# Four graph layers on one core: neighbour lists by a search for ones, with counts from the conversion

## Chip, cores and metric

One core of one Trainium2 chip runs the whole program. The metric is the device time of one execution in microseconds, lower is better; a time is the median of several runs.

## What is computed

`x` is 2048 x 128 in float32, `adj` a 2048 x 2048 matrix of zeros and ones in which each entry is one with a chance of 0.000976562, so that a row has about two ones. Four layers follow, each as `x = x + layer(relu(layernorm(x)), adj)`:

```python
# layer 0: attention over the neighbours, 4 heads of 32
e = leaky_relu(logit_parent[:, None, :] + logit_child[None, :, :], 0.2)
att = softmax(where(adj[..., None] > 0, e, NEG_BIG), axis=1);  einsum('njh,jhf->nhf', att, wh)
# layer 1: mean over the columns' ones
matmul(adj.T, X) * inv_deg[:, None]
# layer 2: three terms of a Chebyshev sum, T1 = adj @ x, T2 = 2 (adj @ T1) - x
T0 @ W[0].T + T1 @ W[1].T + T2 @ W[2].T
# layer 3: den = exp(leaky_relu(s_row[:, None] + s_col[None, :], 0.01)), num = adj @ den
adj @ ((where(num != 0, den / num, 0)) @ XW)
```

## The kernel before

The nodes lie in T = 16 tiles of P = 128 rows. SyncE loads `adj` tile by tile, ACT converts it to bfloat16 (`convert`, L749 to L752) into `A`, raises `a_ready`, and PE transposes each tile (`turn_tile`, L1032); DVE evacuates one half of a transposed tile (`first_half`, L1531), ACT the other, into `AT`. Each engine has one queue, in program order, and all waits are semaphores written out by hand. On DVE `then` waits for the instruction it has just issued.

**The neighbour lists.** Layer 3 needs, for each row, the columns of its ones (at most KM = 8). The kernel before multiplies a tile of `A` by a row of numbers 1 to 2048 (`keys`, giving `M`) and takes the eight largest of each row with one MAX8 (`neighbours`, L1605, into `top8`). Ten of the sixteen tiles are done in the loop L1609 to L1616 over `first_half(6)` to `first_half(15)`: POOL multiplies the first six (L577), DVE the next four itself (L1603). The last six are multiplied by POOL and searched by DVE behind the fourth split of layer 1 (L652 and L1773), with an `iota` for a second row of numbers (L650) ahead.

**Layer 0** (`choose(..., 0, ...)`, path `by_slots`): DVE builds one-hot matrices `G` (L1722, L1725), PE gathers with them (`gather`, L1152), ACT copies the results, DVE forms the weights (`slot_weights`, L1730), PE multiplies (`slot_output`, L1171); two `G` are in flight. POOL has prepared the split table `whp` in L588 to L608, after it had multiplied its six tiles of keys.

**Layer 1**: ACT writes `h1`, DVE splits it into three bfloat16 pieces (`split`, L1483, `pieces_ready`). PE (`first_product`, L1199) multiplies twelve of the sixteen blocks for the first six output tiles, waits for the fourth pieces, ends these tiles and goes on to tile 7; then it needs the first group's `h2` from DVE's `layer1(0)` (L1777) before `turn2(0)` and tiles 8 to 15. `layer1(q)` waits for the group's four copied tiles.

**Layer 2** is two passes of sixteen tiles, each of sixteen float32r products of 256 columns (`wide_rest`, L1234, product at L1222). Their left operands `Ar` are copied by POOL (even tiles, L646) and ACT (odd tiles, L875). ACT copies the results into two buffers `accs`, which DVE frees by `join_wide` (L1499). `first_pieces` gives PE the pieces of pass 1, the loop L1886 to L1895 those of pass 2.

**The list arithmetic** on DVE lies in layer 2: `lists` (L1808) splits the numbers into a high and a low part, PE counts with them behind tile 6 of pass 1 (`prefix`, L1302), `positions` (L1826) orders the rows and builds `Q` and `W`, PE permutes behind tile 13 (`permuted`, L1317), DVE takes up the result in `ordered`, and PE turns it at L1334 between the passes. `turned_rows` then starts two DMAs, whose result `picks` (L1879) compares between `layer2(0)` and `layer2(1)`. `lh_ready`, `perm_ready`, `ind_ready` and `prefix_bank` are the semaphores of these steps.

Of the kernel before, what the change touches and what calls it, by code (L numbers as in the profile page):

```python
# [26 lines left out]
BF16 = mybir.dt.bfloat16  # L27
F16 = mybir.dt.float16
# [5 lines left out]
P = 128  # L34
N = 2048
# [33 lines left out]
EARLY_LISTS = 10  # L69
OWN_KEYS = 6  # L70
# [8 lines left out]
def gnn_stack(nc, x, adj, w0, att0, w2, w3, a3, out):  # L79
    ctx = ExitStack()  # L80
    with ctx:
# [49 lines left out]
        M0 = [at(f"M0_{b}", B + 32 + 4 * b, [P, N], F16) for b in range(2)]  # L131
        key0 = at("key0", B + 43, [P, N], F16)
# [41 lines left out]

        M1 = [at(f"M1_{b}", 172 + 4 * b, [P, N], F16) for b in range(2)]
        key1 = at("key1", 180, [P, N], F16)

        Q = at("Q", 188, [P, T, P], BF16)
        W = at("W", 192, [P, T, PAIRS, 2], BF16)
        hi8 = at("hi8", 192, [P, T, KM])  # L180
        lo8 = at("lo8", 192.5, [P, T, KM])
        G16 = at("G16", 195.375, [P, T * KM, T], BF16)
        I9 = at("I9", 199.375, [P, T, KS], BF16)
        C9 = at("C9", 199.6875, [P, T, KS])
        D9 = at("D9", 200.3125, [P, T, KS - 1])
        E9 = at("E9", 200.875, [P, T, KS - 1], BF16)
        loT = at("loT", 200.875, [PAIRS, P], BF16)
        pos = at("pos", 201.15625, [P, T])
        ph = at("ph", 201.21875, [P, T])
        pl = at("pl", 201.28125, [P, T], BF16)  # L190
        n9 = at("n9", 201.3125, [P, KS])
        cnt = at("cnt", 201.375, [P, 1])
        cs = at("cs", 201.40625, [P, 1])
        over8 = at("over8", 201.4375, [P, KM])
# [5 lines left out]
        L9 = at("L9", 203.0625, [P, T, KM + 1, 2], BF16)  # L200
        mask = at("mask", 200.3125, [P, T, ET], BF16)
        tri2 = at("tri2", 212.125, [P, P], BF16)
# [41 lines left out]
        top8 = const("top8", [P, T, KM])  # L244
# [5 lines left out]
        cdeg = const("cdeg", [P, T])  # L250
# [25 lines left out]
        cmax = nc.alloc_sbuf_tensor_at("cmax", [P, T, H], F32, offset=int(top[0]))  # L276
        xwc = [const(f"xwc_{b}", [P, D]) for b in range(2)]
# [253 lines left out]
        def _(pool):  # L531
# [35 lines left out]
            for k in range(KM):  # L567
                nc.gpsimd.memset(lim[:, k:k + 1], float(P * sum(c > k for c in KCAP))).then_inc(keys_ready, 1)

            rstd_of(0)  # L570

            def keys(it, ring, key):

# [1522 lines left out]
```

## Time and profile before

| | us |
|---|---|
| median of 3 runs | 599.41 (596.18 to 604.35) |
| the profiled execution | 602.81 |
| its span, first to last instruction | 601.1 |
| PE busy | 438.6 (73%) |
| DVE busy | 450.2 (75%) |
| ACT busy | 241.7 (40%) |
| POOL busy | 171.6 (29%) |

Starts in the trace are counted from the first instruction. The stages, by the timeline: the opening with conversions and transposes ends at 87 us, layer 0 at 216 us, layer 1's product runs to 291 us, layer 2 to 402 us, layer 3 to the end. In a timeline's row the bracket is the idle time of the engine just before it and what released it; PEld is the load of weights, DVEq the sequencer of DVE, and a busy PE is modelled.

### The profile page before, as it was taken

The numbers are of one execution on the slowest core, as the hardware profiler recorded it, in microseconds if no ns is written. First come the engines' busy times: TensorE is split into PE (matmuls) and PEld (weight loads), VectorE is DVE, ScalarE is ACT, GpSimd is POOL, SyncE is SP. The second block draws the span as 40 slices with busy tenths as digits, with TensorE's granted clock in tenths as the row PEclk, the third lists the DMA queues.
The fourth block names the chain that finished last, engine by engine and source line by source line (L and its number), as shares of the span: only waits on it lengthen the run. The fifth ranks groups of instructions, "written<-read, shape, count | busy, mean of one in ns | idle before, by whom it ended". The sixth has DMA issues, their size and how long they took to land.

```text
span 601.1 us, 10109 instructions
## 1 busy us (share of the span) xinstructions
PE 438.6 (73%) x3981; PEld 397.3 (66%) x3981; DVE 450.2 (75%) x857; ACT 241.7 (40%) x321; POOL 171.6 (29%) x123
## 2 busy tenths in 40 slices
PE   0687526799999997349799787851598776445996
PEld 0677516799999864125489687731597776445996
DVE  2878885989999868674659968537879999996111
ACT  2579600121111411002555276330244858664563
POOL 2346992001010027810236344213551000000151
PEclk9996557898989868759979799875698978776999
DMA  7788003343334000000000030006540000000011
GB/s 282 312 315 305 17 3 111 114 149 109 105 105 130 28 1 0 0 1 1 0 1 2 2 119 2 0 3 210 177 141 2 0 2 1 0 0 1 1 36 35
DMA packets 13025, 42.39 MB, mean 71 GB/s; under 512 B 1263, under 2 KB 4271, under 8 KB 10799
## 3 DMA queue, kind: packets, MB, share of 16 engines
q1 hardware_dynamic: 9839, 33.28, 15.5%
q0 software_dynamic: 2160, 7.87, 4.3%
q10 hardware_dynamic: 976, 0.59, 0.4%
q8 instruction: 30, 0.49, 0.3%
q14 instruction: 20, 0.16, 0.1%
HBM read 32.24 MB, written 9.48 MB: 69 GB/s over the span
## 4 chain that ended last, share of the span: by engine, by line
PE 43%; DVE 39%; issue 8%; POOL 5%; ACT 3%; DMA 1%; ACTq 0%; DVEq 0%; POOLq 0%
PE bank L1222 10%; PE bank L1160 9%; PE bank L1179 6%; DVE Fl L2025 5%; DVE Fl L2036 5%; PE bank L1195 4%; DVE Fl L2028 4%; POOL M L577 4%; PE bank L1412 3%; PE bank L1162 3%; DVE Fl L2021 2%; PE bank L1402 2%; DVE top L1607 2%; DMA a3B<-in_L_gnn_a 1%; DVE stats L1465 1%
## 5 line engine op out<-in xcount | busy, mean ns | idle before, releaser
L1222 PE MATMUL bank<-pcs,Ar 128*128 128x256 f32 x768 | 99.3, 291 | 7.2 <-DVEq L1497 5.3
L1222 PEld LDWEIGHTS bank<-pcs,Ar 128*128 128x128 f32 x768 | 96.1, 198 | 9.9 <-DVEq L1497 5.9
L646 POOL CAST Ar<-AT 128x2048 fp32r<-128x2048 bf16 x24 | 51.2, 2142 | 171.9 <-PE bank L1222 158.6
L1402 PE MATMUL bank<-ident,Fl 128*128 128x128 f32 x240 | 44.0, 318 | 51.8 <-DVE Fl L2036 51.8
L1160 PE MATMUL bank<-whp,G 128*128 128x136 bf16 x768 | 69.4, 237 | 9.2 <-DVE G L1722 5.2
L1412 PE MATMUL bank<-XW,aT 128*128 128x128 f32 x480 | 72.4, 302 | 0.6
L1402 PEld LDWEIGHTS bank<-ident,Fl 128*128 128x128 f32 x240 | 34.5, 168 | 54.0 <-DVE Fl L2036 54.0
L1412 PEld LDWEIGHTS bank<-XW,aT 128*128 128x128 f32 x480 | 67.0, 217 | 2.0 <-issue 1.7
L1160 PEld LDWEIGHTS bank<-whp,G 128*128 128x128 bf16 x768 | 60.6, 106 | 9.9 <-issue 5.7
L1739 DVE SCALAR_TENSOR_TENSOR zc<-rows,wc,ATc 128x128 f32<-128x128 f32 (+1 forms) x192 | 53.5, 349 | 11.0 <-ACT ATc L827 7.6
L1162 PE MATMUL bank<-AT,G 128*128 (+1 forms) x256 | 59.3, 232 | 0.0
L577 POOL TENSOR_TENSOR M<-A,key 128x2048 f16<-128x2048 bf16 x12 | 49.0, 4111 | 25.8 <-ACT A L752 14.2
L1003 ACT ACTIVATE aT<-bank 128x512 f32<-128x512 f32 x60 | 34.7, 595 | 49.5 <-PE bank L1402 49.5
L1195 PE MATMUL bank<-pcs,A 128*128 128x385 bf16 x256 | 49.8, 361 | 3.3 <-DVEq L1490 3.3
L1179 PE MATMUL bank<-wc,zc 128*128 128x33 f32 x384 | 48.4, 286 | 1.6 <-ACT Oc L834 1.6
L550 POOL TENSOR_TENSOR rstd<-var,power 128x4 f32<-128x4 f32 x8 | 11.3, 1410 | 130.9 <-DVE var L1470 130.9
L1179 PEld LDWEIGHTS bank<-wc,zc 128*128 128x128 f32 x384 | 47.3, 203 | 1.8 <-issue 1.8
L875 ACT CAST Ar<-AT 128x2048 fp32r<-128x2048 bf16 x24 | 45.6, 1908 | 0.0
L1607 DVE MAX8 top<-M 128x8 f32<-128x2048 f16 x16 | 36.6, 2292 | 11.4 <-POOL M L577 11.1
L1195 PEld LDWEIGHTS bank<-pcs,A 128*128 128x128 bf16 x256 | 27.4, 107 | 25.5 <-issue 7.7
L1039 PE MATMUL bank<-identb,A 128*128 128x128 bf16 x256 | 24.4, 271 | 26.6 <-ACT A L752 15.0
L825 ACT COPY wc<-bank 128x408 f32<-128x408 f32 x16 | 8.0, 498 | 84.7 <-PE bank L1162 84.7
(255 smaller groups left out, 753.6 us busy)
## 6 DMA issues: line engine op xcount, KB each, us to landing
a<-in_adj SPq DMA_DIRECT2D x16, 1024.0 KB, 6.7
at_rows<-AT SPq DMA_DIRECT2D x16, 512.0 KB, 4.4
rows<-tau SPq DMA_DIRECT2D x16, 256.0 KB, 3.6
OH<-lo_rows SPq DMA_DIRECT2D x1, 1728.0 KB, 7.1
out<-X SPq DMA_DIRECT2D x4, 256.0 KB, 2.2
AT<-at_rows,idx POOLq DMA_INDIRECT x15, 5.1
W<-in_L_gnn_W ACTq DMA_DIRECT2D x1, 192.0 KB, 6.3
attB<-in_L_gnn_att_weight ACTq DMA_DIRECT2D x1, 128.0 KB, 5.0
```

Source lines behind the costliest of these rows:

```text
L577: nc.gpsimd.tensor_tensor(ring[it % 2][:, :], A[:, it, :], key[:, :], ALU.mult).then_inc(m_ready, 1)
L646: nc.gpsimd.tensor_copy(Ar[t % 4][:, :, :], AT[:, :, t * P:t * P + P]).then_inc(ar_even, 1)
L875: nc.scalar.copy(Ar[t % 4][:, :, :], AT[:, :, t * P:t * P + P]).then_inc(ar_odd, 1)
L1160: nc.tensor.matmul(bank[b % 2][:, WC * c:WC * c + WC], G[b % 2][:, jt, :], whp[:, jt, k, :], start=jt == first and k == 0, stop=jt == end ...
L1162: last = nc.tensor.matmul(bank[2 + b % 2][:, P * c:P * c + P], G[b % 2][:, jt, :], AT[:, jt, bass.ds(it * P, P)], start=jt == first, stop= ...
L1179: last = nc.tensor.matmul(bank[7][:, F1 * h:F1 * h + F1], zc[b][:, c, h, :], wc[b][:, c, F1 * h:F1 * h + F1], start=c == 0, stop=c == NC - 1)
L1195: last = nc.tensor.matmul(bank[b][:, 0:PC], A[:, kt, t * P:t * P + P], pcs[:, kt, 0:PC], start=kt == 0, stop=kt == T - 1)
L1222: last = nc.tensor.matmul(bank[WIDE[number][t % 3]][:, 0:2 * D], Ar[t % 4][:, kt, :], pieces[:, kt, :], start=kt == 0, stop=kt == T - 1)
L1402: last = nc.tensor.transpose(bank[c][:, P * k:P * k + P], Fl[n % 3][:, BANK * c + P * k:BANK * c + P * k + P], ident[:, :])
L1412: last = nc.tensor.matmul(bank[4 + n % 2][:, 0:D], aT[n % 2][:, BANK * c + P * k:BANK * c + P * k + P], XW[:, 4 * c + k, 0:D], start=c == ...
L1607: nc.vector.max(out=top8[:, it, :], in_=ring[it % 2][:, :]).then_inc(top_ready, 1)
L1739: last = nc.vector.scalar_tensor_tensor(zc[b][ps, c, h, :], rows[b % 2][ps, P * h:P * h + P], wc[b][ps, c, H * F1 + h:H * F1 + h + 1], ATc ...
```

## The change

`convert` lets ACT's conversion sum each row as it goes, so `rdeg` holds each row's number of ones. For a tile, DVE makes eight needles, one for each k below the row's count and zero elsewhere, and MAX_INDEX returns the columns at which the needles are found in the tile of `A` itself, one after the other; `near` holds them as integers. The products with the rows of numbers, POOL's and DVE's, and both `iota` of 2048 numbers are gone. Ten searches stand in the loop as before, the other six behind the second one-hot matrix ahead of layer 0's branch. `lists` reads high and low part by shift and mask; it stands behind `layer1(1)`, `positions` behind `layer1(2)`, `permutation` (`Q`, and `W` for the rows) between the last two `first_pieces`, and `placed` (the rest of `W`) behind them. `prefix` on PE stands behind tile 10 of layer 1's product, ACT copies its result, `permuted` stands behind tile 4 and `turned_lists` behind tile 9 of pass 1. `ordered` and `turned_rows` come one and two groups after the first, and `picks` ahead of `layer2(0)`. Buffers `Q` and `W` move to where `A` was.

```diff
-            def keys(it, ring, key):
-                pool.wait_ge(a_ready, it + 1)
-                if it >= 2:
-                    pool.wait_ge(top_ready, it - 1)
-                nc.gpsimd.tensor_tensor(ring[it % 2][:, :], A[:, it, :], key[:, :], ALU.mult).then_inc(m_ready, 1)
...
-            for it in range(OWN_KEYS):
-                keys(it, M0, key0)
...
-            for it in range(EARLY_LISTS, T):
-                keys(it, M1, key1)
...
-                nc.scalar.copy(A[:, it, :], a32[it % 4][:, :]).then_inc(a_ready, 1)
+                nc.scalar.activation(A[:, it, :], a32[it % 4][:, :], ACT.Copy,
+                                     accum_out=rdeg[:, it:it + 1]).then_inc(a_ready, 1)
...
+                    if t == PREFIX:
+                        act.wait_ge(prefix_bank, 1)
+                        nc.scalar.copy(CN[:, :], bank[6][:, 0:T * KS + KS]).then_inc(cn_copied, 1)
...
+                    if t == PREFIX:
+                        prefix()
...
             def permuted():
+                pe.wait_ge(proj_ready, T)
                 pe.wait_ge(perm_ready, 1)
...
-            wide_rest(pcs2, 1, 3, between={6: prefix, 13: permuted})
+            def turned_lists():
+                pe.wait_ge(lh_ready, 1)
+                nc.tensor.transpose(bank[5][0:PAIRS, 0:P], LH[:, :, 0], ident[:, :]).then_inc(lo_bank, 1)
+            wide_rest(pcs2, 1, 3, between={4: permuted, 9: turned_lists})
...
-                then(nc.vector.tensor_tensor(ring[it % 2][:, :], A[:, it, :], key[:, :], ALU.mult))
-            def neighbours(it, ring):
-                nc.vector.max(out=top8[:, it, :], in_=ring[it % 2][:, :]).then_inc(top_ready, 1)
+                then(nc.vector.tensor_scalar(needle[it % 2][:, :], krow[:, :], rdeg[:, it:it + 1], None, ALU.is_lt))
+                nc.vector.max_index(out=near[:, it, :], in_max=needle[it % 2][:, :],
+                                    in_values=A[:, it, :]).then_inc(near_ready, 1)
...
-                if it - 6 < OWN_KEYS:
-                    dve.wait_ge(m_ready, it - 6 + 1)
-                else:
-                    dve.wait_ge(top_ready, it - 6 - 1)
-                    keys(it - 6, M0, key0)
-                neighbours(it - 6, M0)
+                if it - 6 < FOUND_FIRST:
+                    neighbours(it - 6)
...
             one_hot(1, 1)
+            for it in range(FOUND_FIRST, FOUND_SECOND):
+                neighbours(it)
             choose(dve, 0, *counted(by_slots, over_all))
...
-            for it in range(EARLY_LISTS, T):
-                dve.wait_ge(m_ready, OWN_KEYS + it - EARLY_LISTS + 1)
-                neighbours(it, M1)
...
-                then(nc.vector.tensor_copy(cdeg[:, gq], dg))
...
-                then(nc.vector.tensor_tensor(G16[:, :, :], flat.unsqueeze(2).to_broadcast([P, T * KM, T]),
-                                             thr[:, :].unsqueeze(1).to_broadcast([P, T * KM, T]), ALU.is_ge))
-                then(nc.vector.tensor_reduce(hi8[:, :, :].rearrange("p i k -> p (i k)"), G16[:, :, :], AX_X, ALU.add))
...
+                then(nc.vector.tensor_scalar(low8[:, :, :], near[:, :, :], P - 1, None, ALU.bitwise_and))
+                then(nc.vector.tensor_scalar(high8[:, :, :], near[:, :, :], 7, None, ALU.logical_shift_right))
...
-                dve.wait_ge(prefix_bank, 2)
-                then(nc.vector.tensor_copy(C9[:, :, :].rearrange("p i k -> p (i k)"), bank[4][:, 0:T * KS]))
-                then(nc.vector.tensor_copy(n9[:, :], bank[5][:, 0:KS]))
+                dve.wait_ge(cn_copied, 1)
...
+            for q in range(NG - 2):
+                layer1(q)
...
             lists()
+            layer1(NG - 2)
+            first_pieces(0)
+            positions()
+            layer1(NG - 1)
+            first_pieces(NG - 2)
+            permutation()
+            first_pieces(NG - 1)
+            placed()
             for q in range(NG):
                 if q == 1:
-                    positions()
-                if q == NG - 1:
                     ordered()
+                if q == 2:
+                    turned_rows()
...
-            turned_rows()
-            layer2(0)
+            high_rows()
+            within_lists()
             picks()
-            for q in range(1, NG):
+            for q in range(NG):
                 layer2(q)
```

The order of DVE in the loop over the last tiles, before, where it forms its own keys (`M`, products L1603) and searches them (`top`, L1607):

```order
L1534 COPY AT<-bank 128x8x128
L1538 TENSOR_SCALAR some<-bank 128x16
L1603 TENSOR_TENSOR M_0_106<-A,key_108 128x2048
L1607 MAX top_223<-M_0_106 128x8
L1534 COPY AT<-bank 128x8x128
```

and now, with the needles (L1596) and the search of `A` (L1597):

```order
L1527 COPY AT<-bank 128x8x128
L1531 TENSOR_SCALAR some<-bank 128x16
L1596 TENSOR_SCALAR needle_249<-krow,rdeg 128x8
L1597 MAX_INDEX near<-needle_249,A 128x8
L1527 COPY AT<-bank 128x8x128
```

A product of 2048 elements has given way to one of eight, in every round. On DVE at the branch into layer 0, before:

```order
L1722 TENSOR_TENSOR G_91<-iota,slotb 128x1664
L1725 TENSOR_TENSOR G_91<-iota,slotb 128x384
L1722 TENSOR_TENSOR G_92<-iota,slotb 128x1664
L1725 TENSOR_TENSOR G_92<-iota,slotb 128x384
L427 TENSOR_LOAD dense
```

and now (two of the six searches stand here, the other four follow in the same form):

```order
L1710 TENSOR_TENSOR G_92<-iota,slotb 128x1664
L1713 TENSOR_TENSOR G_92<-iota,slotb 128x384
L1596 TENSOR_SCALAR needle_249<-krow,rdeg 128x8
L1597 MAX_INDEX near<-needle_249,A 128x8
L1596 TENSOR_SCALAR needle_250<-krow,rdeg 128x8
L1597 MAX_INDEX near<-needle_250,A 128x8
```

Six needles and six searches have come between the one-hot matrices and the branch. On DVE from the split of the fourth group into layer 1, before:

```order
L1488 CAST pcs<-rest 128x4x128
L1489 TENSOR_TENSOR pcs<-rest,pcs 128x4x128
L1607 MAX top_223<-M_0_162 128x8
L1607 MAX top_223<-M_1_163 128x8
L1607 MAX top_223<-M_0_162 128x8
L1607 MAX top_223<-M_1_163 128x8
L1607 MAX top_223<-M_0_162 128x8
L1607 MAX top_223<-M_1_163 128x8
L1781 COPY cdeg<-accs_115 128x4
L1782 TENSOR_SCALAR inv<-accs_115 128x4
```

and now:

```order
L1481 CAST pcs<-rest 128x4x128
L1482 TENSOR_TENSOR pcs<-rest,pcs 128x4x128
L1770 TENSOR_SCALAR inv<-accs_112 128x4
L1771 TENSOR_TENSOR deg<-accs_112,inv 128x4
L1772 RECIPROCAL deg<-deg 128x4
```

The six searches are gone from between the split and `layer1(0)`, and so is the copy `cdeg`.

## Rows read from the trace of the kernel before

**Rows 1.** The chain that ended last, in order of time: start us, us, what
```profile
28.57 3.81 DVE W L1568
...
224.71 4.43 DVE rest L1487
229.17 4.17 DVE pcs L1488
```

**Rows 2.** Timeline of POOL: start us, us, engine line op names xcount [idle before]
```profile
28.16 8.13 POOL L577 TENSOR_TENSOR M<-A,key 128x2048 f16<-128x2048 bf16 x2 [7.89 <-issue]
...
70.14 1.51 POOL L603 CAST whp<-rest 128x544 bf16<-128x544 f32 x1
...
224.40 8.64 POOL L577 TENSOR_TENSOR M<-A,key 128x2048 f16<-128x2048 bf16 x2
```

**Rows 3.** Timeline of DVE, the loop over the last tiles and what follows
```profile
47.39 0.69 DVE L1534 COPY AT<-bank 128x1024 bf16<-128x1024 bf16 x1
47.99 0.16 DVE L1538 TENSOR_SCALAR some<-bank 128x16 bf16<-128x16 f32 x1
48.08 2.28 DVE L1607 MAX8 top<-M 128x8 f32<-128x2048 f16 x1
50.28 0.67 DVE L1534 COPY AT<-bank 128x1024 bf16<-128x1024 bf16 x1
...
83.10 1.23 DVE L1603 TENSOR_TENSOR M<-A,key 128x2048 f16<-128x2048 bf16 x1
...
86.58 0.26 DVE L1619 COPY tauT<-bank 64x128 f32<-64x128 f32 x1
...
102.74 3.36 DVE L1739 SCALAR_TENSOR_TENSOR zc<-rows,wc,ATc 128x128 f32<-128x128 f32 x12 [6.52 <-ACT ATc L827]
```

**Rows 4.** Timeline of DVE, the fourth split, layer 1 and the last pieces
```profile
213.18 0.69 DVE L1487 TENSOR_TENSOR rest<-h,pcs 128x512 f32<-128x512 f32 x1
213.91 0.43 DVE L1488 CAST pcs<-rest 128x512 bf16<-128x512 f32 x1
...
254.97 0.15 DVE L1781 COPY cdeg<-accs 128x4 f32<-128x4 f32 x1
...
262.94 0.43 DVE L1514 TENSOR_SCALAR h<-h 128x512 f32<-128x512 f32 x1
...
291.74 1.43 DVE L1781 COPY cdeg<-accs 128x4 f32<-128x4 f32 x1 [3.86 <-ACT accs L858]
...
309.90 0.43 DVE L1495 CAST pcs<-ys 128x512 fp32r<-128x512 f32 x1 [5.37 <-ACT ys L910]
```

**Rows 5.** Timeline of PE, the opening, layer 1 and layer 2
```profile
32.42 2.73 PE L1063 MATMUL bank<-W,hT 128*128 128x136 f32 x18 [2.43 <-DVE W L1568]
...
234.16 11.08 PE L1195 MATMUL bank<-pcs,A 128*128 128x385 bf16 x56 [3.28 <-DVEq L1490]
263.48 1.11 PE L1260 MATMUL bank<-ident,h 128*128 128x128 f32 x4 [18.23 <-DVEq L1515]
264.38 13.23 PE L1195 MATMUL bank<-pcs,A 128*128 128x385 bf16 x64
...
280.47 10.72 PE L1195 MATMUL bank<-pcs,A 128*128 128x385 bf16 x64
...
308.89 11.35 PE L1222 MATMUL bank<-pcs,Ar 128*128 128x256 f32 x92
...
321.24 12.94 PE L1222 MATMUL bank<-pcs,Ar 128*128 128x256 f32 x112
338.60 1.62 PE L1321 MATMUL bank<-W,Q 128*128 128x108 bf16 x16 [4.42 <-DVEq L1854]
340.00 6.08 PE L1222 MATMUL bank<-pcs,Ar 128*128 128x256 f32 x32
...
377.80 0.65 PE L1260 MATMUL bank<-ident,h 128*128 128x128 f32 x4 [3.60 <-DVEq L1515]
```

**Rows 6.** Timeline of ACT: small activation, conversions with a copy between, copy of layer 1
```profile
50.43 0.25 ACT L779 ACTIVATE vcol<-WX 128x64 f32<-128x64 f32 x1
...
54.47 1.91 ACT L752 CAST A<-a 128x2048 bf16<-128x2048 f32 x1
...
57.18 1.92 ACT L752 CAST A<-a 128x2048 bf16<-128x2048 f32 x1
...
238.42 0.48 ACT L858 COPY accs<-bank 128x385 f32<-128x385 f32 x1 [0.81 <-PE bank L1195]
```

More of the change, by code:

```diff
@@ L172, in gnn_stack @@
         s3 = at("s3", 192, [P, GT, D])
[L175 to L186, printed above, removed]
-        loT = at("loT", 200.875, [PAIRS, P], BF16)
[L188 to L194, printed above, removed]
+        Q = at("Q", 48, [P, T, P], BF16)
+        W = at("W", 52, [P, T, PAIRS, 2], BF16)
+        I9 = at("I9", 206.5, [P, T, KS], BF16)
+        CN = at("CN", 206.8125, [P, T * KS + KS])
+        C9 = CN[:, 0:T * KS].rearrange("p (i k) -> p i k", k=KS)
+        n9 = CN[:, T * KS:T * KS + KS]
+        D9 = at("D9", 207.5, [P, T, KS - 1])
+        E9 = at("E9", 208.0625, [P, T, KS - 1], BF16)
+        mask = at("mask", 207.5, [P, T, ET], BF16)
+        pos = at("pos", 208.34375, [P, T])
+        ph = at("ph", 208.40625, [P, T])
+        pl = at("pl", 208.46875, [P, T], BF16)
+        low8 = at("low8", 207.5, [P, T, KM], U32)
+        high8 = at("high8", 208, [P, T, KM], U32)
+        deg8 = at("deg8", 208.0625, [P, 1])
+        over8 = at("over8", 208.09375, [P, KM])
+        loT = at("loT", 200.875, [PAIRS, P], BF16)
         LH = at("LH", 201.5, [P, PAIRS, 2])
@@ L249, in gnn_stack @@
         lim = const("lim", [P, KM])
-        cdeg = const("cdeg", [P, T])
         bad = const("bad", [P, 1])
@@ L276, in gnn_stack @@
         cmax = nc.alloc_sbuf_tensor_at("cmax", [P, T, H], F32, offset=int(top[0]))
+        L9 = nc.alloc_sbuf_tensor_at("L9", [P, T, KM + 1, 2], BF16, offset=int(top[0]))
+        tri2 = nc.alloc_sbuf_tensor_at("tri2", [P, P], BF16, offset=int(top[0]) + 576)
+        needle = [nc.alloc_sbuf_tensor_at(f"needle_{b}", [P, KM], BF16, offset=int(top[0]) + 832 + 32 * b) for b in range(2)]
         xwc = [const(f"xwc_{b}", [P, D]) for b in range(2)]
@@ L1197, in first_part, with prefix @@
                 return last
+            def prefix():
+                pe.wait_ge(tri_ready, 1)
+                pe.wait_ge(ind_ready, 1)
+                flat = I9[:, :, :].rearrange("p i k -> p (i k)")
+                ranks9 = bank[6][:, 0:T * KS].rearrange("p (i k) -> p i k", k=KS)
+                nc.tensor.matmul(bank[6][:, 0:T * KS], tri2[:, :], flat, start=True, stop=False)
+                for it in range(T - 1):
+                    nc.tensor.matmul(ranks9[:, it + 1:T, :], onesb[:, :],
+                                     I9[:, it:it + 1, :].to_broadcast([P, T - 1 - it, KS]), start=False, stop=False)
+                nc.tensor.matmul(bank[6][:, 0:T * KS], zeros[:, :], flat, start=False, stop=True)
+                for it in range(T):
+                    last = nc.tensor.matmul(bank[6][:, T * KS:T * KS + KS], onesb[:, :], I9[:, it, :], start=it == 0, stop=it == T - 1)
+                last.then_inc(prefix_bank, 1)
             def first_product(turn, project):
```

83 lines of the change are left out of this document (32 added, 51 removed).

## Prediction

> **What bounds the kernel now.** I read the busy times first: PE and DVE are busy for about three quarters of the span each, neither for all of it, so the time is made of handovers between the two. So next came the chain that ended last in order of time, and in it the instructions that are far longer than their like. There are three of these on DVE: a subtraction of 128x128 elements that takes 3.81, and in the fourth split of layer 1 a subtraction of 4.43 and a cast of 4.17 [rows 1]. The first three splits do the same two in 0.69 and 0.43 [rows 4]. Each time POOL is in one of its products for the lists, two of which start at 28.16 and two at 224.40 [rows 2]; a stretched instruction ends when the product does. Then I read PE's timeline for its idle time between 20 and 402 us: 2.43 on the first stretched instruction, 3.28 on the fourth split, 18.23 on the group h of layer 1, which stands behind the six searches, 4.42 on the permutation in pass 1 of layer 2, 3.60 on h of layer 2's second group, which stands behind picks [rows 5]. The change touches the work behind each of these five waits. Layer 3 from 402 on is untouched and I leave it at its old length. What is new is the search itself, of which the trace of before has no instance; its price decides the sign.
>
> **The price of a search.** The nearest row is MAX8 over the same 2048 elements of a row: 2.28, and 2.20 from its start to the next instruction's [rows 3]. Both read one stream and give eight results. From below, DVE's own product of a bfloat16 tile, which handles elements faster, takes 1.23 [rows 3]; from above, two passes (needles by halves, or a first pass to clear) would be 4.6 and three 6.9. I take 2.3 and 0.1 for loading eight needles, since MAX8 is the row closest in form; and 0.2 for making them, by the 0.16 of the small comparison in the loop with the wait behind it [rows 3]. In the DVE microarchitecture reference of the Trainium skill, the section on the match hardware describes the search as a load of eight needles and one stream that is compared with all eight at once. By that rule the two and three passes would not occur and the sum below would stand as it is; no row here shows it.
>
> **The opening: -2.4.** POOL no longer multiplies at 28 us, so the stretched subtraction falls to well below a microsecond, and PE's products of layer 0, which waited 2.43 for it [rows 5], start when PE is free. Beyond 2.43 nothing is gained, as PE's own queue is next. ACT's conversions now carry a sum. Bounds per conversion are 0 and the 0.25 of ACT's small activation [rows 6], if reading the sum is an instruction of its own. I take 0.1. ACT does a conversion and a copy in 2.71 [rows 6], so a tile costs it at most 2.96, less than DVE's round below: hidden there.
>
> **The loop of ten searches: -5.2.** Before, it lasts from 47.39 to 86.58, 39.2 in all or 3.9 a round [rows 3], set by POOL's product (two take 8.13 [rows 2]) or by DVE's own. Now a round is 0.60 and 0.09 for the copy and the comparison (47.39 to 48.08), 0.2 for the needles, 0.1 and 2.2 for the search: 3.2. POOL starts its tables `whp` some 16 us earlier, since the four products just ahead of them (twice 8.13 [rows 2]) are gone, and is then busy beside seven or eight rounds. The needles are made by a small instruction that may be held up by it, as the 4-element copy at 291.74 was, 1.43 instead of 0.15 [rows 4]. Bounds are 0 and 1.3 per round; I take 0.25, since a POOL instruction here is about 1 to 1.5 long [rows 2] and DVE's turn comes at any point of it. Ten rounds of 3.2 and 2 for this are 34.0. The SBUF page of the Trainium skill (State Buffer, on the shared port pair) has it as a lock held for the whole instruction, whoever comes first. The three stretched instructions of the trace agree, 4.43 against 0.69. That rule speaks against this part: by it each needle could wait out a whole cast of POOL, 1.51, which in eight rounds would be 12 and not 2. The tables themselves stay ahead of the gather: they start earlier by 16, the gather by the 7.6 of this part and the last.
>
> **The six searches ahead of layer 0: +8.8.** They stand between the second one-hot and the first weights. Each costs 2.55 (0.2, 0.1, 2.25), together 15.3. DVE was idle there for 6.52 anyway, until PE had gathered and ACT had copied [rows 3]; that idle time covers 6.5. PE gets on with two gathers meanwhile and then waits for the third one-hot matrix, which stands behind the first weights; from there layer 0 runs at PE's own pace, so nothing is regained before its end. Opening, loop and searches make +1.2 at the end of layer 0.
>
> **Layer 1: -21.1 up to its first group, then nothing.** With POOL idle, the two instructions of the fourth split lose 3.7 each, and the pieces are ready 7.5 earlier, near 226.6 in the old count. PE is busy with the heads of six tiles until 230.9 (234.16 less 3.28), so the wait of 3.28 is gone and PE is next. It ends a tile's last four products in 0.67 (64 in 10.72 [rows 5]), so tile 3 is done at 233.6 and copied at 234.1. layer1(0) took from 254.97 to 263.37 [rows 4], 8.4, less 0.2 for the copy cdeg: h is there at 242.3 instead of 263.4. PE has reached tile 7's end at 240.3 and waits 2, not 18.23. Its next product starts at 242.4 instead of 263.48: 21.1 less. Of this the six searches and their waits for POOL are the largest part. Behind it PE does tiles 8 to 15 as before, and prefix in addition, 1.1 (between the rows at 308.89 and 321.24 it took that in pass 1). The first four tiles took 13.23 after the long wait and the next four 10.72 [rows 5]: after 18 us without work PE ran at the lower clock level for a while. After 2 us it may not. I set 1.1 of those 2.5 against the prefix, 0 in sum, bounds -1.4 and +1.1. The needed indicator `I9` is ready within 1 us of PE's arrival at the end of tile 10. lists (2 to 3 us, since near needs only a shift and a mask) and positions (3) lie where DVE waits for tile 11 and tile 15. Between the last two first_pieces DVE was idle 5.37 for ACT's projections [rows 4]; permutation, one comparison of 2048 elements like MAX8's 2.28 and two of 240 and 480, I estimate at 3.4 to 5. If that cover is short, PE waits for the rest.
>
> **The end of layer 1: -0.5.** cdeg at 291.74 took 1.43 beside POOL's copy; its place may be taken by the next instruction, so I count a third of it.
>
> **Layer 2, pass 1: -6.2.** From 308.89 to 346.08 PE needed 37.2 for 236 wide products (92, 112 and 32 [rows 5]). The list work is now ahead, so the wait of 4.42 is gone, the lower clock behind it (32 in 6.08, where 92 took 11.35) and the prefix. 236 at 0.1234 are 29.1, the permutation 1.6, the turned lists 0.3: 31.0. ACT's and POOL's copies of `Ar` and the two result buffers have to keep up; they did in the stretch of 92. Bounds are -4.4 and -7.
>
> **Layer 2, pass 2: -4.5.** The comparison of picks leaves the place between its first two groups and stands in front, where DVE has time between its last pieces and the first four tiles of the pass (36 and 16 products at 0.12 and a load of ACT's table), over 6 us; the DMAs for it start about three tile groups earlier. The wait of 3.60 at 377.80 goes [rows 5], and about 1 for the lower clock behind it. The first group may still meet POOL's copies. Bounds -2 and -6.
>
> **Sum.** 1.2 - 21.1 + 0 - 0.5 - 6.2 - 4.5 = -31.1. The profiled execution took 602.81, with a span of 601.1; by its own count the changed kernel would take 571.7. The median of the runs before is 599.41, so I predict 568.
>
> **Rivals.** (1) The search takes two passes, 4.6: 2.3 more for each of sixteen, all on DVE's path once the loop is bound by DVE, +36.8: 605, no change that can be told. For it: a search must clear, compare and give out; against it: MAX8 gives out eight results within its 2.28. (2) The slower side: the search takes three passes or more, 6.9 each, 73.6 more, in the loop and ahead of layer 0: 642. The gain is used up from 4.3 per search, and over 2% is lost from 5.0. Against it: the same. (3) POOL is not what stretches the three instructions. Then the first pieces come at 234.1, tile 3 is copied at 238.9 [rows 6], h comes at 247.1, which is 4.8 later, and the opening keeps its 2.4: 575.5. For it only that the trace shows times and no port; against it, the coincidence in all three. (4) Layer 2 gives nothing: permutation and placed hold up the last pieces, `Ar` or the buffers become the limit, or the clock is lower in a denser stretch: 10.7 back, 579. (5) The conversion with a sum is slow, say 1.2 more: ACT's pace of 3.9 sets the loop, 10 times 0.5: 573.
>
> **Chances.** Forecast 0.62, (1) 0.06, (2) 0.05, (3) 0.07, (4) 0.12, (5) 0.08. About 2% can be told from no change for this kernel, that is below 587.4 or above 611.4. Faster: 0.62 + 0.07 + 0.12 + 0.08 = 0.89; the same 0.06; slower 0.05. The forecast's own bounds are 560 (the search near the 1.23 of the product would save 6.4 ahead of layer 0, and some 2 in the loop, where ACT is next) and 577; with (3) to (5) the range is 560 to 582, which leaves out (1) and (2).
>
> **What would show it.** Right: a search of 2.2 to 2.4; the loop's rounds near 3.4; the subtraction of the opening below 0.5; rest and pcs of the fourth split at 0.69 and 0.43; PE's wait at its first product on h in layer 1 near 2; no wait for perm_ready in pass 1 and none of 3.6 in pass 2; DVE's first weights of layer 0 starting 1 later than at 102.74. Wrong: a search over 4; needles of 1 us or more, round after round; a wait of PE for the last pieces; wide products slower than 0.123.

## The result and the profile after

The changed kernel takes 570.8 us (median of 4 runs, 568.0 to 571.6) against 601.6 for the kernel before beside it (4 runs, 596.2 to 604.4): ratio 0.949, 95% interval 0.941 to 0.957, faster. Later runs of the same kernel give 568.7 (`control`) and 567.5 (`control_again`), ratios 0.948 and 0.943. One execution of `lists_late` (579.0), one of `spread` (581.3, at a granted clock of 0.77 against 0.86 and 0.87) and one of the kernel before beside `control_again` (605.3) count as slow, and the medians and ratios given leave them out. The first profiled execution took 571.59 with a span of 569.8.

PE is now busy for 423.8 us of the span (74%) and DVE for 431.4 (76%). First the opening and the loop on DVE's timeline (start us, us, instruction, idle time before it), which answer to [rows 3]:

```profile
13.38 0.29 DVE L1545 TENSOR_TENSOR w0a<-W,attB 128x128 f32<-128x128 f32 x1 [13.38 <-DMA a3B<-in_L_gnn_a]
...
31.20 0.29 DVE L1561 TENSOR_TENSOR W<-W 128x128 f32<-128x128 f32 x1
...
47.18 0.69 DVE L1527 COPY AT<-bank 128x1024 bf16<-128x1024 bf16 x1
47.78 0.16 DVE L1531 TENSOR_SCALAR some<-bank 128x16 bf16<-128x16 f32 x1
47.87 0.22 DVE L1596 TENSOR_SCALAR needle<-krow,rdeg 128x8 bf16<-128x8 f32 x1
48.12 0.09 DVE L1597 MATCH_VALUE_LOAD near<-needle,A 128x8 bf16 x1
48.20 2.28 DVE L1597 FIND_INDEX8 near<-needle,A 128x8 uint32<-128x2048 bf16 x1
50.40 0.67 DVE L1527 COPY AT<-bank 128x1024 bf16<-128x1024 bf16 x1
...
60.79 1.10 DVE L1596 TENSOR_SCALAR needle<-krow,rdeg 128x8 bf16<-128x8 f32 x1
...
81.19 0.27 DVE L1607 COPY tauT<-bank 64x128 f32<-64x128 f32 x1
...
102.68 2.28 DVE L1597 FIND_INDEX8 near<-needle,A 128x8 uint32<-128x2048 bf16 x1
106.47 3.36 DVE L1727 SCALAR_TENSOR_TENSOR zc<-rows,wc,ATc 128x128 f32<-128x128 f32 x12 [1.50 <-issue]
```

The search exists now and has its price: needles 0.22, their load 0.09, the search 2.28, 2.53 from one to the next. The subtraction of the opening takes 0.29 instead of 3.8 [rows 1]. A round of the loop takes 3.2, the loop 34.0 (47.18 to 81.19) instead of 39.2. Two needles in it take 1.10 and 1.09. The first weights of layer 0 start at 106.47; the 1.50 ahead of them ended on nothing that another engine did ("issue"). In program order only semaphore waits that were long met and DVE's own branch into layer 0 stand there, so I put the time down to the branch; no run takes the branch out. The loop starts only 0.2 earlier than in [rows 3] because in this one execution the load of the weights landed 2.8 late: DVE's first instruction is at 13.38, at 10.59 in the execution of before.

Then the fourth split and layer 1 on DVE, for [rows 4]:

```profile
229.26 0.69 DVE L1480 TENSOR_TENSOR rest<-h,pcs 128x512 f32<-128x512 f32 x1
229.99 0.43 DVE L1481 CAST pcs<-rest 128x512 bf16<-128x512 f32 x1
...
237.30 0.17 DVE L1770 TENSOR_SCALAR inv<-accs 128x4 f32<-128x4 f32 x1 [6.16 <-ACT accs L840]
...
259.56 0.17 DVE L1770 TENSOR_SCALAR inv<-accs 128x4 f32<-128x4 f32 x1 [2.95 <-ACT accs L840]
```

and layer 1 and 2 on PE, for [rows 5]:

```profile
245.69 0.66 PE L1262 MATMUL bank<-ident,h 128*128 128x128 f32 x4 [2.34 <-DVEq L1508]
246.18 8.08 PE L1180 MATMUL bank<-pcs,A 128*128 128x385 bf16 x48
254.98 0.23 PE L1190 MATMUL bank<-I,tri 128*128 128x160 bf16 x1 [0.71 <-DVEq L1797]
...
298.28 0.94 PE L1311 MATMUL bank<-W,Q 128*128 128x108 bf16 x16 [0.36 <-DVEq L1838]
299.03 9.33 PE L1224 MATMUL bank<-pcs,Ar 128*128 128x256 f32 x80
...
308.23 12.56 PE L1224 MATMUL bank<-pcs,Ar 128*128 128x256 f32 x108
323.04 14.18 PE L1224 MATMUL bank<-pcs,Ar 128*128 128x256 f32 x116 [2.25 <-ACT Ar L860]
...
348.42 0.66 PE L1262 MATMUL bank<-ident,h 128*128 128x128 f32 x4 [1.61 <-DVEq L1508]
```

PE waits 2.34 for the first group of h (18.23 before), 0.71 for the indicator, 0.36 for the permutation (4.42 before) and 1.61 instead of 3.60 in pass 2 [rows 5]. On DVE a new wait shows: 6.16 for ACT's copies of PE's results ahead of `layer1(0)`. At the next one, ahead of `layer1(2)`, it waited 6.23 before and waits 2.95 now, since `lists` has moved into it. Time ahead of those two places is free on DVE.

### The profile page after: what moved, and what is told of

It is laid out like the page before. It is cut to its first block, busy times and chain, and to the rows that moved or that the text cites. A ratio compares the mean times of both kernels' runs of the same rounds, so it can differ in the third digit from the quotient of the medians.

```text
span 569.8 us, 10121 instructions
## 1 busy us (share of the span) xinstructions
PE 423.8 (74%) x3981; PEld 387.3 (68%) x3981; DVE 431.4 (76%) x877; ACT 243.0 (43%) x338; POOL 113.2 (20%) x110
## 4 chain that ended last, share of the span: by engine, by line
PE 44%; DVE 42%; issue 6%; ACT 3%; DMA 2%; POOL 2%; ACTq 0%; DVEq 0%; POOLq 0%
PE bank L1224 13%; PE bank L1145 7%; DVE near L1597 6%; DVE Fl L2027 6%; PE bank L1164 5%; PE bank L1180 5%; DVE Fl L2038 5%; DVE Fl L2030 4%; PE bank L1405 3%; DVE Fl L2023 3%; PE bank L1395 2%; PE bank L1147 2%; DMA a3B<-in_L_gnn_a 2%; DVE zc L1727 2%; DVE stats L1458 1%
## 5 line engine op out<-in xcount | busy, mean ns | idle before, releaser
L1224 PE MATMUL bank<-pcs,Ar 128*128 128x256 f32 x768 | 95.8, 286 | 7.4 <-DVEq L1490 4.1
L1224 PEld LDWEIGHTS bank<-pcs,Ar 128*128 128x128 f32 x768 | 93.3, 193 | 9.2 <-DVEq L1490 4.5
L1145 PE MATMUL bank<-whp,G 128*128 128x136 bf16 x768 | 67.5, 233 | 21.0 <-DVE G L1713 21.0
L634 POOL CAST Ar<-AT 128x2048 fp32r<-128x2048 bf16 x24 | 49.1, 2054 | 168.0 <-PE bank L1224 154.3
L1145 PEld LDWEIGHTS bank<-whp,G 128*128 128x128 bf16 x768 | 59.2, 105 | 21.9 <-DVE G L1713 13.7
L1395 PEld LDWEIGHTS bank<-ident,Fl 128*128 128x128 f32 x240 | 33.8, 165 | 53.1 <-DVE Fl L2038 53.1
L1180 PE MATMUL bank<-pcs,A 128*128 128x385 bf16 x256 | 44.3, 333 | 0.0
L1024 PEld LDWEIGHTS bank<-identb,A 128*128 128x128 bf16 x256 | 20.6, 121 | 26.3 <-issue 18.8
L1180 PEld LDWEIGHTS bank<-pcs,A 128*128 128x128 bf16 x256 | 25.5, 100 | 18.1 <-issue 1.8
L2038 DVE SCALAR_TENSOR_TENSOR Fl<-ZB,zti,Fl 128x2048 f32<-128x2048 f32 x15 | 36.8, 2456 | 0.3
```

The source lines that it names most:

```text
L634: nc.gpsimd.tensor_copy(Ar[t % 4][:, :, :], AT[:, :, t * P:t * P + P]).then_inc(ar_even, 1)
L1024: last = nc.tensor.transpose(bankb[2 * (it % 2) + grp][:, P * k:P * k + P], A[:, it, P * jt:P * jt + P], identb[:, :])
L1145: nc.tensor.matmul(bank[b % 2][:, WC * c:WC * c + WC], G[b % 2][:, jt, :], whp[:, jt, k, :], start=jt == first and k == 0, stop=jt == end ...
L1180: last = nc.tensor.matmul(bank[b][:, 0:PC], A[:, kt, t * P:t * P + P], pcs[:, kt, 0:PC], start=kt == 0, stop=kt == T - 1)
L1224: last = nc.tensor.matmul(bank[WIDE[number][t % 3]][:, 0:2 * D], Ar[t % 4][:, kt, :], pieces[:, kt, :], start=kt == 0, stop=kt == T - 1)
L1395: last = nc.tensor.transpose(bank[c][:, P * k:P * k + P], Fl[n % 3][:, BANK * c + P * k:BANK * c + P * k + P], ident[:, :])
```

## The experiments

All numbers are us. Each kernel is the changed kernel with one edit. `control` is also the better yardstick for stages, since its weights landed when those of before did: DVE's first instruction is at 10.53, `first_half(0)` at 25.90 (25.96 before).

**control**, nothing edited.

> The changed kernel once more, unaltered, as the yardstick for the runs beside it. Both theories: 568 to 572 us, ratio to the kernel before 0.949, and the same stages as in its first profile to about 0.5 us: first slot weights at 59.3 us behind the start of the loop, fourth split's rest 0.69 us, layer 1's first group of h at 245.6. One question is open in its first profile: the loop began only 0.2 us earlier than before although the W subtraction lost its 3.5 us, because VectorE's opening as a whole began 2.8 us later there. If that was chance of the weights' transfer, the loop starts near 44.5 here; if something in the new opening delays it, near 47.2 again.

Measured 568.7, ratio 0.948 (0.944 to 0.952), span 566.3.

```profile
44.01 0.69 DVE L1527 COPY AT<-bank 128x1024 bf16<-128x1024 bf16 x1
...
103.07 3.36 DVE L1727 SCALAR_TENSOR_TENSOR zc<-rows,wc,ATc 128x128 f32<-128x128 f32 x12 [1.25 <-issue]
...
233.67 0.17 DVE L1770 TENSOR_SCALAR inv<-accs 128x4 f32<-128x4 f32 x1 [6.07 <-ACT accs L840]
```

The loop starts at 44.01, 3.4 before the kernel before's. So the opening did gain, and the 0.2 of the first profile was chance. `no_sum` below has the chance again (loop at 47.41, first instruction after a load of 10.60 us, against 7.75 in `control`).

**pool_opening**, two of GpSimd's products and their row of numbers back in the opening (buffers, semaphore and the arguments of `iota` left out here):

```diff
+            nc.gpsimd.iota(key0[:, :], ...)
...
             rstd_of(0)
 
+            pool.wait_ge(m_ready, 1)
+            pool.wait_ge(hT_ready, 4)
+            for b in range(2):
+                pool.wait_ge(a_ready, b + 1)
+                nc.gpsimd.tensor_tensor(M0[b][:, :], A[:, b, :], key0[:, :], ALU.mult).then_inc(m_ready, 1)
             pool.wait_ge(logits_ready, 1)
```

> The changed kernel with the iota of keys and two of GpSimd's key products put back into the opening, behind the waits that they had; nothing reads them. Theory (same port): the W subtraction goes from 0.29 to about 3.8 us, TensorE's transfer of rows behind it waits, the loop of searches starts 2.4 to 3.5 us later relative to first_half(0), and the total grows by 2 to 3 us, since VectorE is the bound up to layer 0. Rival: the opening waits on the adjacency's transfers, so the loop starts where the control's does (relative to first_half(0)) and the total stays.

Measured 572.6, ratio 0.956 (0.952 to 0.960): 4.0 over the control.

```profile
27.17 8.14 POOL L580 TENSOR_TENSOR M<-A,key 128x2048 f16<-128x2048 bf16 x2 [7.18 <-issue]
```

```profile
27.84 3.54 DVE L1571 TENSOR_TENSOR W<-W 128x128 f32<-128x128 f32 x1
31.31 0.68 DVE L1537 COPY AT<-bank 128x1024 bf16<-128x1024 bf16 x1
...
47.70 0.69 DVE L1537 COPY AT<-bank 128x1024 bf16<-128x1024 bf16 x1
```

The subtraction is back at 3.54, in a kernel that differs by these products and their `iota` alone; it ends at 31.38, the first product near 31.2 (half of 8.14 behind 27.17). The loop starts 3.7 later. The rival is out. The price came out above the expectation's 2 to 3.

**pool_layer1**, the same ahead of layer 1:

```diff
             pool.wait_ge(h_ready, 2 * NG)
+            nc.gpsimd.iota(key1[:, :], ...)
+            pool.wait_ge(m_ready, 1)
+            for b in range(2):
+                nc.gpsimd.tensor_tensor(M1[b][:, :], A[:, 10 + b, :], key1[:, :], ALU.mult).then_inc(m_ready, 1)
             for q in range(NG - 1):
                 rstd_group(2, q)
```

> The changed kernel with GpSimd's iota and two key products (128x2048) put back ahead of layer 1's variances; nothing reads them. Theory (GpSimd's 16-bit products hold up VectorE's instructions with two operands in SBUF): rest of the fourth split back from 0.69 to about 4.4 us, pcs from 0.43 to about 4.2, so the split ends 7.5 us later, of which TensorE had little slack: layer1(0)'s start moves by 1 to 4 us and the total by as much, 572 to 575. Rival (the two long durations came from layer 1's first product or ScalarE's copies beside them, not from GpSimd): rest and pcs stay under 1 us and the total stays at the control's.

Measured 574.3, ratio 0.957 (0.953 to 0.961): 5.7 over the control, 7.7 between the spans.

```profile
226.29 8.64 POOL L645 TENSOR_TENSOR M<-A,key 128x2048 f16<-128x2048 bf16 x2
```

```profile
226.61 4.42 DVE L1488 TENSOR_TENSOR rest<-h,pcs 128x512 f32<-128x512 f32 x1
231.07 4.15 DVE L1489 CAST pcs<-rest 128x512 bf16<-128x512 f32 x1
...
241.94 0.17 DVE L1778 TENSOR_SCALAR inv<-accs 128x4 f32<-128x4 f32 x1 [5.99 <-ACT accs L848]
```

Both durations of [rows 1] are back to a tenth. GpSimd's `iota` ends ahead of `rest` (at 226.21), so it is the products. They take 8.64, 4.3 each: the first ends near 230.6 and `rest` 0.4 behind it at 231.03, the second at 234.93 and `pcs` 0.3 behind it at 235.22. layer1(0) starts 8.3 later than in the control, 7.4 after taking off what this execution was late at layer 0's end (217.99 against 217.10). I had expected the start to move by 1 to 4 and the total by as much. PE has less slack there: it waits 4.58 for the split, and 5.7 of the 7.4 (medians) or 6.8 (spans, less the 0.9) are paid.

**six_behind**, the six searches where the six maxima were:

```diff
-FOUND_SECOND = 16
+FOUND_SECOND = 10
```

> The changed kernel with only ten searches ahead of layer 0 and the other six where the kernel before had six maxima, behind the fourth split. Theory (a search costs 2.53 us wherever it stands, 15.2 for six, and the branch into layer 0 costs nothing where a wait covers it): layer 0 starts 9 to 10 us earlier (6.5 us wait ahead of the first weights again, in which the 1.5 us of the branch lie), and layer 1's first group starts 9 to 10 later than that gives, since 15.2 us stand behind the split against the 6.2 us that VectorE waited there: the total within 1 us of the control's. Rival (the shift of the six searches is itself worth something, since TensorE's clock in layer 0 or the loads profit by either place): total 3 us or more away from the control's, either way.

Measured 568.5, ratio 0.948 (0.945 to 0.952): 0.2 under the control. DVE's timeline, and PE's:

```profile
95.11 3.36 DVE L1727 SCALAR_TENSOR_TENSOR zc<-rows,wc,ATc 128x128 f32<-128x128 f32 x12 [7.46 <-ACT ATc L809]
...
256.57 0.17 DVE L1770 TENSOR_SCALAR inv<-accs 128x4 f32<-128x4 f32 x1 [4.64 <-ACT accs L840]
```

```profile
206.81 23.90 PE L1180 MATMUL bank<-pcs,A 128*128 128x385 bf16 x128
241.02 1.11 PE L1262 MATMUL bank<-ident,h 128*128 128x128 f32 x4 [10.30 <-DVEq L1508]
241.92 10.23 PE L1180 MATMUL bank<-pcs,A 128*128 128x385 bf16 x48
```

Layer 0 starts 8.0 sooner (9.0 relative to the loop) and ends 10.3 sooner, and PE has h of group 0 only 1.05 sooner. So this part of the change is worth nothing by itself. It moves PE's pause from one place to the other, and the granted clock is lower around the pause. The windows of the first 15 us of layer 0 (PE, PEld, DVE, ACT, POOL busy, then PEclk, DMA share and GB/s), of the control and of `six_behind`:

```profile
95.00:110.00 15.00, 2.83 (x41) 2.65 (x39) 13.64 (x26) 0.88 (x2) 0.00 (x0) 0.68 0.13 46
```

```profile
95.00:110.00 15.00, 11.92 (x184) 11.75 (x181) 14.76 (x41) 2.05 (x6) 0.00 (x0) 1.00 0.33 107
```

With the six ahead, layer 0 takes 114.0 from its first weights to layer 1's first product (103.07 to 217.10); with the six behind 111.7. In `six_behind` the 48 products behind the pause take 10.23 against 8.09 in the control, 2.1 more (from 240 to 256 the granted clock is 0.80 against 1.00). In this pair of executions the two losses cancel, like the two pauses. The 2.3 of layer 0 is no fixed price, though: with the same six searches ahead of it the stage takes 111.2 (`no_sum`) to 114.3 (`pool_layer1`) in seven profiled executions, and 113.4 in the kernel before, which has none there.

**lists_late**, the list arithmetic alone back between the passes, in its new and cheaper form:

```diff
-            wide_rest(pcs2, 1, 3, between={4: permuted, 9: turned_lists})
+            wide_rest(pcs2, 1, 3, between={6: prefix, 13: permuted})
...
+            turned_lists()
             wide_rest(pcs1, 2, 3, turn_group(3, 2), project3)
...
             for q in range(NG):
                 if q == 1:
+                    positions()
+                    permutation()
+                    placed()
+                    within_lists()
+                if q == NG - 1:
                     ordered()
-                if q == 2:
-                    turned_rows()
...
+            turned_rows()
             high_rows()
-            within_lists()
+            layer2(0)
             picks()
```

`lists` stands behind the last pieces again, and `prefix` is gone from layer 1.

> The changed kernel with the list arithmetic back where the kernel before had it: indicators and L9 behind the last pieces, the prefix matmuls at tile 6 of pass 1, positions, permutation and W ahead of the second group of sums, the permuting matmuls at tile 13, the turn of LH between the passes, the copies of the fourth group's lists ahead of layer 2, picks behind layer2(0). The searches stay where the change put them. Theory (the place of the list arithmetic is what gave passes 1 and 2 their gain): stages up to tile 15 of layer 1 as in the control or 1 us sooner; pass 1 ends 6 us later against them and pass 2 another 4.5 to 5.5, the total 10 to 12 us over the control's 568.7, so 579 to 581. Rival (passes 1 and 2 gained because TensorE came into them without the 14.8 us pause of layer 1 and with a higher clock, the place of the lists being worth little): total within 4 us of the control's.

Measured 574.6 (570.2 to 575.5), ratio 0.953 (0.943 to 0.962), span 573.8: 5.9 over the control's median and 7.5 over its span, under the expected 10 to 12 and over the rival's 4. The interval of the ratio overlaps the control's (0.944 to 0.952), so the total by itself decides nothing; the argument rests on the stages. PE's timeline:

```profile
314.82 0.94 PE L1305 MATMUL bank<-W,Q 128*128 128x108 bf16 x16 [2.10 <-DVEq L1834]
315.58 5.51 PE L1220 MATMUL bank<-pcs,Ar 128*128 128x256 f32 x32
...
352.80 0.66 PE L1258 MATMUL bank<-ident,h 128*128 128x128 f32 x4 [3.60 <-DVEq L1503]
```

Pass 2 was expected right: from 321.09 to 364.53 it takes 43.4, as before the change (346.08 to 389.52), against 37.7 in the control, and the wait of 3.60 is back to the hundredth. Pass 1 was not: from its long run of wide products it takes 34.0 here, 31.4 in the control and 37.2 before. So of pass 1's gain 2.5 is the place of the lists. The other 3.2 I put down to the cheaper arithmetic, which this kernel keeps; no run has the old arithmetic in the new kernel. `lists` takes 7.2 on DVE (289.51 to 296.73), before 11.5 (311.37 to 322.82), where a comparison of 128x2048 took 4.03 and its sum 2.29:

```profile
312.05 4.03 DVE L1817 TENSOR_TENSOR G<-top,thr 128x2048 bf16<-128x2048 f32 x1
316.11 2.29 DVE L1819 TENSOR_REDUCE hi<-G 128x128 f32<-128x2048 bf16 x1
```

In the control the same `lists` takes only 2.4 (250.56 to 252.98). Three of its instructions are stretched at the late place, where GpSimd copies `Ar` (two copies from 290.26 to 294.10, one from 294.73 to 296.64); one of them late, and then in the control:

```profile
290.52 1.81 DVE L1794 TENSOR_SCALAR high<-near 128x128 uint32<-128x128 uint32 x1
```

```profile
251.57 0.23 DVE L1799 TENSOR_SCALAR high<-near 128x128 uint32<-128x128 uint32 x1
```

So the new place has also taken `lists` away from beside GpSimd.

Without the prefix in layer 1, PE goes from h of group 0 to the end of tile 15 in 24.8 (244.78 to 269.58), with it in 26.8: the prefix and the wait ahead of it cost 2.0 there.

**no_sum**, ScalarE's conversion without its row sum. The counts are set to 0, so every list is empty and layer 3 has no neighbours to sum:

```diff
-                nc.scalar.activation(A[:, it, :], a32[it % 4][:, :], ACT.Copy,
-                                     accum_out=rdeg[:, it:it + 1]).then_inc(a_ready, 1)
+                nc.scalar.copy(A[:, it, :], a32[it % 4][:, :]).then_inc(a_ready, 1)
```

> The changed kernel with ScalarE's conversion as a plain copy again, without its row sum; the counts of neighbours are set to zero, so every list is empty and the sums are left out of the computation. Theory (ScalarE's read of the accumulator costs 0.2 us a tile and VectorE's rounds of 3.3 us in the loop hide it there; ahead of the loop TensorE's transposes and VectorE's first halves have waits for ScalarE): conversions every 2.6 us or less instead of 2.8, loop start and end 0 to 1 us earlier, total within 1.5 us of the control's. Rival (the opening and the loop follow ScalarE's pace): 16 times 0.2, some 3 us less. A second question: the searches' needles are all zeros here and are found at once in the first positions; if FIND_INDEX8 scans all 2048 whatever it finds, it still takes 2.28 us.

Measured 568.6, ratio 0.947 (0.940 to 0.954). The conversions come every 2.70 instead of 2.80 (51.80 to 54.50, not the 2.6 expected); the loop takes 33.8 against 34.0. The total is the control's: no cost of the sum can be seen. The searches find zeros in the first positions and take as long as ever:

```profile
48.44 2.29 DVE L1597 FIND_INDEX8 near<-needle,A 128x8 uint32<-128x2048 bf16 x1
```

**spread** and **spread_deeper**, the sixteen searches laid into DVE's waits:

```diff
-FOUND_SECOND = 16
-FOUND_THIRD = 16
+FOUND_SECOND = 12
+FOUND_THIRD = 14
...
             for q in range(NG - 2):
                 layer1(q)
+            indicator()
             for it in range(FOUND_THIRD, T):
                 neighbours(it)
             lists()
```

`indicator` is the part of `lists` that needs `rdeg` alone and raises `ind_ready`. `spread_deeper` has 8, 10 and 13 for the three constants.

> The changed kernel with its six searches that stand ahead of layer 0 spread over the waits that the two runs before show on VectorE: two ahead of layer 0 (5.1 us of searches and 1.3 of branch, where six_behind shows a wait of 7.5 us), two behind the fourth split (5.1, where the control waits 6.1), two behind layer1(1) (5.1, where the control waits 2.95 and six_behind 4.64), with the lists' indicator ahead of the last two so that TensorE's prefix does not wait for them. Theory (a search costs 2.53 us only where VectorE has no wait): layer 0 ends 10 us sooner, 8 to 10 of that is left at layer 1's first group, 7 to 9 at the end of layer 1: total 559.5 to 562. Rival (layer 1 is bound from its start by TensorE and its clock, which falls where TensorE waits, so that time won ahead of it is lost again as in six_behind): total 565 or more.

> As spread, but with eight searches in the loop of first halves, two ahead of layer 0, three behind the fourth split and three behind layer1(1). Theory: each of the two rounds without a search gives at most 2.53 us, but ScalarE's conversions come every 2.8 us there, so the loop gives 2 to 5 us; the additional search behind the split costs 1.5 (7.6 against 6.1), the one behind layer1(1) up to 2.5: total within 2 us of spread's. Rival (VectorE has hidden slack in layer 1 beyond the waits seen): total 3 us or more below spread's.

Measured 561.0 and 561.3, ratios 0.934 (0.926 to 0.942) and 0.936 (0.929 to 0.943), spans 557.7 and 557.3. Rows of `spread`, DVE and PE:

```profile
95.31 3.36 DVE L1727 SCALAR_TENSOR_TENSOR zc<-rows,wc,ATc 128x128 f32<-128x128 f32 x12 [3.02 <-ACT ATc L809]
...
225.00 0.17 DVE L1770 TENSOR_SCALAR inv<-accs 128x4 f32<-128x4 f32 x1 [0.74 <-ACT accs L840]
```

```profile
233.40 0.65 PE L1262 MATMUL bank<-ident,h 128*128 128x128 f32 x4 [2.35 <-DVEq L1508]
...
270.99 2.93 PE L1224 MATMUL bank<-pcs,Ar 128*128 128x256 f32 x12 [4.70 <-DVEq L1490]
```

The time won ahead of layer 0 is kept: PE takes h 8.7 sooner than in the control and still waits only 2.35 for it. The two searches behind layer1(1) cost 0.6 ahead of pass 1 (4.70 against 4.06). `spread_deeper` gets to layer 1 6.0 sooner still and pays it back: the wait ahead of pass 1 grows to

```profile
269.97 2.93 PE L1224 MATMUL bank<-pcs,Ar 128*128 128x256 f32 x12 [7.64 <-DVEq L1490]
```

so three searches at each of the two places are more than DVE's waits there cover, and no hidden slack shows.

**control_again**, **spread_again** and **spread_even** (10, 13 and 15 for the constants), five rounds on one chip:

> The changed kernel once more beside the two placements, on one chip. Theory: 567 to 571 us, ratio to the kernel before 0.945 to 0.951.

> Ten searches in the loop, two ahead of layer 0, two behind the fourth split, two behind layer1(1), once more beside the changed kernel. Theory: 7 to 8.5 us under control_again, ratio to the kernel before 0.934 to 0.936.

> As spread, but three searches ahead of layer 0, two behind the fourth split, one behind layer1(1). In spread's profile VectorE still waits 3.0 us ahead of layer 0 and TensorE waits 0.64 us longer than in the control ahead of pass 1. Theory: the third search ahead of layer 0 takes the 3.0 us but leaves the branch's 1.3 us bare, which costs 0.5 to 1 us; one search less behind layer1(1) gives the 0.64 back: within 1 us of spread_again. Rival (the search behind layer1(1) holds up more than the wait ahead of pass 1 shows): 2 us or more below spread_again.

Measured 567.5, 558.3 and 560.5; ratios 0.943 (0.939 to 0.946), 0.928 (0.923 to 0.932) and 0.932 (0.927 to 0.937). `spread` beats the changed kernel by 9.2 here, above the 7 to 8.5 of its theory. `spread_even` is 2.1 slower, more than the 1 of its theory, though the intervals overlap. In the profiles its layer 0 starts 1.7 later than that of `spread_again` (95.55 against 93.86) and takes 114.5 against 111.6, and its end of layer 1 gives 0.6 back. But `spread` and `spread_again`, one and the same kernel, differ by about 1.5 in each of these as well (95.31, and 113.2 long), so which of the two placements is better stays open.

## Why the prediction held, and which of its steps missed

Ends of stages against the kernel before: the running sum of the forecast, and what the control and the first profile show (the latter 2.8 late from the start).

| up to | forecast | control | first profile |
|---|---|---|---|
| start of the loop | -2.4 | -3.4 | -0.2 |
| end of the loop (`tauT`) | -7.6 | -8.5 | -5.4 |
| first weights of layer 0 | +1.2 | +0.3 | +3.7 |
| PE takes h of group 0 | -19.9 | -21.4 | -17.8 |
| pass 1's long run begins | -20.4 | -22.4 | -18.8 |
| end of pass 1 | -26.6 | -28.2 | -25.3 |
| end of pass 2 | -31.1 | -33.9 | -31.0 |
| end of the span | -31.1 | -34.8 | -31.3 |

- *The price of a search.* 2.53 against 2.55, shown in sixteen searches. Rivals (1) and (2), two or three passes at 4.6 and 6.9, are out: a search takes 2.28, as MAX8 does [rows 3]. The Vector Engine (DVE) Microarchitecture Reference of the Trainium skill, in its section on the match/index hardware, has the search as one stream that is compared with eight needles at once; the 2.28 agrees with that.
- *The opening, -2.4.* The mechanism is shown by `pool_opening`; the size is 3.4 to 3.7. Beyond 2.43 I let PE's queue take over, but DVE itself is the engine that sets the start of the loop, and it got its whole 3.5 back.
- *The loop, -5.2.* Measured -5.2. Two needles of the first profile were long, 1.10 and 1.09, the others at most 0.32; together the ten lost 1.9 to GpSimd, close to the 2 of the forecast, but in two rounds and not in equal parts. On GpSimd the first of them meets this:

```profile
60.64 1.22 POOL L593 TENSOR_TENSOR whp<-rest,whp 128x544 bf16<-128x544 f32 x1
```

  The needle begins at 60.79 and ends at 61.89, the product at 61.86. It waits for the one instruction that runs, not for the table. The page SBUF — State Buffer of the Trainium skill, in its section on the two separate sides, has an exclusive lock that is held for the whole instruction. The traces agree for this needle and for `rest` and `pcs` in `pool_layer1`: they end 0.03, 0.4 and 0.3 behind the product beside them. The 12 us that I worked out from it as a worst case needed every needle to fall at the start of an instruction.
- *Six searches, +8.8.* Measured +8.9, but two things that I had not counted nearly cancelled, and that is luck. The 1.25 to 1.50 that I put down to the branch, once hidden in the wait of 6.52, came on top. `over` and `slotb` lost 1.4, since GpSimd's tables had moved away from beside them (`slotb` at 84.50 takes 0.29); 1.0 of it reached the one-hot matrices, the rest became a wait for PE. In layer 0 itself 0.7 came on top, which is less than its executions differ by (see `six_behind`). That layer 0 runs at a fixed pace behind its start was too simple.
- *Layer 1, -21.1 and 0.* Measured -21.7 and, from h of group 0 to the end of tile 15, -0.9. The first number has three parts. GpSimd's products beside the split are 7.4 (`pool_layer1`). Then the maxima of before waited for GpSimd's products between them, four times, 7.2 in all:

```profile
240.73 2.29 DVE L1607 MAX8 top<-M 128x8 f32<-128x2048 f16 x1 [2.05 <-POOL M L577]
```

  The six maxima with these waits took 20.8 (234.20 to 254.97); six searches in the same place take 15.2 (`six_behind`): 5.6 less, since the searches wait for no product. And the leaving of the six gives 9.1, 15.2 less the 6.1 that DVE then waits. Together 22.1, less the 0.7 by which layer 0 got longer. Of the 9.1 the stages ahead pay 8.9 (the bullet above); `six_behind` shows that the move is worth nothing. So the forecast's sentence that the six searches are the largest part holds for the stage and not for the kernel. Behind h the prefix cost 2.0, not 1.1, and the clock gave 2.9, not 1.1 (27.7 before to 24.8 in `lists_late`, neither with a prefix there); they cancelled within the bounds. `lists` took 2.4, `positions` 2.7 and `permutation` 3.4, as estimated.
- *The end of layer 1, -0.5.* Measured -0.1. The delays of `cdeg` and the instruction behind it, 1.43 and 1.80, stayed as 1.35 and 1.79 on the next two.
- *Pass 1, -6.2.* Measured -5.8. I put all of it on the place of the lists. `lists_late` shows 2.5 for the place; the other 3.2 is left in a kernel with the old place and the new arithmetic.
- *Pass 2, -4.5.* Measured -5.7, all of it the place of `picks` and of the lists with it (`lists_late`). The wait of 3.60 did not go, as the forecast has it; 1.61 of it stays.
- *Rivals (3), (4), (5).* (3) is out by both products put back, (4) by the two passes, (5) by `no_sum` and by conversions every 2.80 in the changed kernel.

So the mechanisms were right in the main, and the total agrees better than its parts. Against an execution that starts like that of before, the stages gained 34.8 and not 31.1: 1.0 more in the opening, 0.6 and 0.5 in layer 1, 1.2 in pass 2, 0.9 in layer 3, which I had left alone, and 0.4 less in pass 1. The first profiled execution came so near, 571.59 against a forecast of 571.7, mainly because it ran 2.8 late by chance.

## What to carry to other kernels

Before work is moved off one wait, look what the move uncovers on the same engine: all sixteen searches ahead of layer 0 were worth no more than ten, and the same six laid by twos into the places where the engine waited for others gave 8 to 9 us with no work removed. An instruction several times as long as its like is a clue to who runs beside it; putting only that neighbour back is a cheap proof. A single profile can start some us late, so stages are compared from a mark behind the first loads.

## What the runs showed that was not expected

- Between DVE's last search and the first weights of layer 0 lie 1.22 to 1.52 us of idle time with "issue" in all seven profiled executions with the six searches ahead. The branch into layer 0 is what stands there in program order; that it is the cause is not shown by a run of its own.
- FIND_INDEX8 takes 2.28 or 2.29 whether the ones lie far apart or eight zeros stand at the row's start.
- Behind a pause of PE the granted clock can be lower: 48 products take 10.23 after a wait of 10.30 and 8.09 after one of 2.35. What a pause costs differs from execution to execution: layer 0 behind the same six searches takes 111.2 to 114.3.
- A DVE instruction beside one of GpSimd can stretch to about its end even when it is small: a needle of 128x8 takes 1.10 instead of 0.22, a shift of 128x128 1.81 instead of 0.23.
- An activation with a row sum adds a second instruction, ACTIVATION_READ_ACCUMULATOR, of about 0.2, but the distance of the conversions grows by 0.1 only.
